# A reader-less product behind every stage of a recurrent scan on TensorE

## The diff under test

A seventh PSUM bank, `idle_bank`, is set up. After each stage's products, and after what `behind` places there, TensorE issues one more f16 product into that bank: 512 columns where the step has no `behind`, 256 where it has one (also in those steps whose `behind` issues nothing), and 512 behind the products of the conditioning vector, which is what the last argument 0 sets. Nothing reads the bank, nothing waits for these products, and they wait for nothing.

```diff
+IDLE_COLUMNS, BEHIND_COLUMNS = 512, 256
...
-        ada_bank, fill_bank = ps("ada_bank"), ps("fill_bank")
+        ada_bank, fill_bank, idle_bank = ps("ada_bank"), ps("fill_bank"), ps("idle_bank")
...
-            def one_step(t, behind=None):
+            def idle_products(columns):
+                for at in range(0, columns, 512):
+                    wide = min(512, columns - at)
+                    pe.matmul(idle_bank[:, 0:wide], w_hi[:, 0, 0, 0:P], w_hi[:, 0, 1, 0:wide], start=True, stop=True)
+
+            def one_step(t, behind=None, taken=BEHIND_COLUMNS):
                 for s in range(STAGES):
...
                     high_blocks((2, 3), (0, 1, 2, 3)).then_inc(s_mm, 1)
                     if behind is not None:
                         behind(s)
+                    idle_products(IDLE_COLUMNS if behind is None else IDLE_COLUMNS - taken)
...
             for m in range(ADA):
-                one_step(ADA_AT + m, lambda s: ada_part(m, s))
+                one_step(ADA_AT + m, lambda s: ada_part(m, s), 0)
```

## The computation

```
def _derivative(q, p, drive, coupling, bias):
    i_couple = jnp.tanh(q) @ coupling.T
    dq = q - q ** 3 / 3.0 - p + drive + i_couple + bias
    dp = EPSILON * (q + ALPHA - BETA * p)
    return (dq, dp)

def _rk4_step(q, p, drive, coupling, bias):
    dq1, dp1 = _derivative(q, p, drive, coupling, bias)
    dq2, dp2 = _derivative(q + 0.5 * DT * dq1, p + 0.5 * DT * dp1, drive, coupling, bias)
    dq3, dp3 = _derivative(q + 0.5 * DT * dq2, p + 0.5 * DT * dp2, drive, coupling, bias)
    dq4, dp4 = _derivative(q + DT * dq3, p + DT * dp3, drive, coupling, bias)
    q_next = q + DT / 6.0 * (dq1 + 2 * dq2 + 2 * dq3 + dq4)
    p_next = p + DT / 6.0 * (dp1 + 2 * dp2 + 2 * dp3 + dp4)
    ...
(_, _), q_trace_tbn = jax.lax.scan(scan_fn, (q0, p0), drive_tbn)
...
x = x + _L0_attn_ref(_L0_cond_ref(cond_2048, cond_2048, x, ...), L0_attn_Wqkv_w, L0_attn_Wqkv_b)
x = x + _L0_ffn_ref(_L0_cond2_ref(x, cond_2048, ...), ...)
```

## Where the time went without the edit

| what | value |
|---|---|
| time, median of 3 runs (lowest to highest) | 5296.73 us (5296.2 to 5300.87) |
| the profiled execution's own time | 5296.68 us |
| its span | 5294.9 us |
| PE, PEld (TensorE's matmuls and weight loads) busy | 85%, 71% |
| DVE (VectorE) busy | 79% |
| ACT (ScalarE), POOL (GpSimd) busy | 43%, 33% |
| granted TensorE clock, mean of the span (1 is 2.4 GHz, 0.50 is 1.2 GHz) | 0.701 |

### Its profile

The page is one execution under the profiler, slowest core; times in us unless marked ns, Lnnn a source line. Parts: engine busy times, 40 slices in busy tenths (PEclk is TensorE's granted clock), DMA queues, the critical chain, the costliest instruction groups (busy, mean ns, idle before and its releaser), DMA issues. The chain is left out here.

```text
span 5294.9 us, 213524 instructions
## 1 busy us (share of the span) xinstructions
PE 4524.0 (85%) x79177; PEld 3744.4 (71%) x79177; DVE 4172.0 (79%) x25401; ACT 2299.9 (43%) x10591; POOL 1725.2 (33%) x6044
## 2 busy tenths in 40 slices
PE   6898878878888788788787576899999999789899
PEld 5796666666666666666666465687777787568787
DVE  8999999999999999999999587677777777621123
ACT  4434433334334333343343565555555555432243
POOL 2444444444444444444443332232333222100000
PEclk5555555555555555555555788899999999899999
DMA  3000010010100100100001321222222222140221
GB/s 111 20 21 2 1 23 1 2 22 1 18 7 1 23 1 2 22 1 11 14 1 23 109 101 59 79 76 84 69 95 72 82 70 76 38 146 32 70 74 40
DMA packets 228443, 225.44 MB, mean 43 GB/s; under 512 B 81612, under 2 KB 151700, under 8 KB 227640
## 3 DMA queue, kind: packets, MB, share of 16 engines
q1 hardware_dynamic: 226416, 216.25, 13.5%
q0 software_dynamic: 448, 0.69, 0.1%
q10 hardware_dynamic: 904, 0.15, 0.0%
HBM read 160.37 MB, written 56.67 MB: 41 GB/s over the span
## 5 line engine op out<-in xcount | busy, mean ns | idle before, releaser
L411 PEld LDWEIGHTS bank<-tanh_parts,w_lo 128*128 128x128 f16 x32768 | 1037.6, 105 | 836.0 <-ACT tanh_parts L263 806.6
L263 ACT ACTIVATE tanh_parts<-ys 128x8 f16<-128x8 f32 x4096 | 858.9, 210 | 1735.9 <-DVE ys L543 1735.9
L411 PE MATMUL bank<-tanh_parts,w_lo 128*128 128x4 f16 x32768 | 1211.4, 169 | 447.5 <-ACT tanh_parts L263 305.3
L419 PE MATMUL bank<-tanh_parts,w_hi 128*128 128x8 f16 x32768 | 1180.0, 173 | 24.2 <-DVE tanh_parts L533 17.0
L419 PEld LDWEIGHTS bank<-tanh_parts,w_hi 128*128 128x128 f16 x32768 | 1037.3, 104 | 31.3 <-DVE tanh_parts L533 21.6
L543 DVE TENSOR_TENSOR_SCAN ys<-mix,bank 128x24 f32<-128x24 f32 x4096 | 823.9, 203 | 101.1 <-PE bank L419 33.7
L264 ACT ACTIVATE tanh_full<-ys 128x8 f32<-128x8 f32 x4096 | 804.6, 196 | 0.0
L533 DVE TENSOR_TENSOR tanh_parts<-tanh_full,tanh_parts 128x8 f16<-128x8 f32 x4096 | 646.3, 164 | 1.6 <-ACT tanh_full L264 1.1
L1383 POOL TENSOR_TENSOR t_w_qk<-t_raw_qk,t_w_qk 128x512 fp32r<-128x512 f32 x128 | 168.2, 1336 | 683.6 <-ACT t_w_qk L1547 683.6
L759 PE MATMUL t_bank<-t_x,t_w_qk 128*128 128x512 f32 x1536 | 361.5, 391 | 12.8 <-DVE t_x L1803 12.8
L759 PEld LDWEIGHTS t_bank<-t_x,t_w_qk 128*128 128x128 f32 x1536 | 290.1, 189 | 74.0 <-DVE t_x L1803 13.5
(11 more groups left out here) (210 smaller groups left out, 9271.4 us busy)
## 6 DMA issues: line engine op xcount, KB each, us to landing
t_raw_qk<-L_cond_qkv_w_dram SPq DMA_DIRECT2D x128, 256.0 KB, 3.2
t_raw_vo<-L_cond_qkv_w_dram SPq DMA_DIRECT2D x16, 1024.0 KB, 5.1
t_raw_vo<-L_cond_out_w_dram SPq DMA_DIRECT2D x16, 1024.0 KB, 5.1
n<-t_parts SPq DMA_DIRECT2D x14, 1024.0 KB, 6.6
u_t<-u_out SPq DMA_DIRECT2D x32, 256.0 KB, 2.7
swapped_t<-u_out SPq DMA_DIRECT2D x256, 32.0 KB, 1.9
u<-u_t SPq DMA_DIRECT2D x32, 256.0 KB, 2.6
swapped<-swapped_t SPq DMA_DIRECT2D x32, 256.0 KB, 2.9
```

Source lines behind the costliest of these rows:

```text
L263: act.activation(tanh_parts[:, u, at, :, 0], ys[:, s, at, :, 2], ACT.Tanh, scale=1.0 / SCALE).then_inc(s_th, 1)
L411: pe.matmul(sums[:, :, 2], w_lo[:, w_of, k, m * P:(m + 1) * P], tanh_parts[:, u, k, :, 0], start=(m % 2 == 0 and k == 0), stop=False, skip ...
L419: last = pe.matmul(sums[:, :, 1:3], w_hi[:, w_of, k, m * P:(m + 1) * P], tanh_parts[:, u, k], start=False, stop=(m % 2 == 1 and k == C - 1 ...
```

## Measured

Run time went up by 0.63%.

The changed kernel took 5331.4 us (median of 4 runs, 5328.55 to 5334.59), the kernel before 5297.36 us beside it: the ratio is 1.0063, with a 95% interval of 1.0046 to 1.0081. It is slower by 34 us.

A forecast was written before the change was run, and what follows sets the result against it. A closed loop of ScalarE, TensorE and VectorE, 1.36 us a stage, was taken to bound the scan, with VectorE capping the gain; two thirds of its 101.1 us idling, 65 us off, gave 5232 us, range 5130 to 5325.

The forecast's parts named there:

- The step that failed first: In the scan: added columns lift TensorE's granted clock from 0.50 to about 1.00 for most of its length.
- the term that priced it: VectorE's idling before its 4,096 scans, 101.1 us in all: two thirds of it would go, 65 us off.
- The named way to the other side: Clock stays 0.50, product and weight load overrun by 0.03 us in about 1,660 stages: about 5,345 us; slower overall 0.24.

## Review

### Why the prediction was wrong

The prediction was a gain of 65 us, to 5232 us, through a higher TensorE clock; measured was a loss of 34 us, to 5331.4 us.

**The main cause of the measured time: 96 stages in which the hole was already full.** In the 24 steps that multiply the conditioning vector, the new product of 512 columns came behind two products that alone filled the hole, TensorE's free time of 0.48 us between the last product of one stage and the first of the next. Those stages went from 1.35 to 1.71 us, and the stretch from 130.9 to 162.6 us: 31.7 of the 34 us. With the product taken away there and left everywhere else the kernel took 5299.16 us, ratio 1.0003 to the kernel before, with an interval from 0.9994 to 1.0013; with the product there alone it took 5337.25 us, ratio 1.0074, interval 1.0057 to 1.0091; with 256 columns there alone the stretch grew by 12.0 us instead of 31.8. So it is the excess over the hole that costs. These two kernels with products in that stretch alone took some 10 and 6 us more than the stretch explains. That excess lies in stalls that every kernel here has once in a chunk: TensorE's waits for nothing that the profile shows are 41.1 us with the 512 columns and 37.1 with the 256, against 30.5 before.

**The step that failed first: that the added columns would lift the scan to full clock.** The prediction's evidence for it was a stretch behind the scan where products of 256 columns run back to back at a granted clock of 1.00. The scan with one long product among 32 short ones is another load: it stayed at 0.50, the 1.2 GHz level, throughout. With two products of 512 columns a stage, and TensorE busy for 150.00 of 150 us in the profile, it was still 0.50, and the kernel took 5861.99 us. With eight such products a stage it rose (0.99 in the window), and those take 1.7 us at full clock where 0.48 us are free.

**The size of what a full clock would give was about right, but not by the term that priced it.** The prediction expected the short products to lose only some ns each, about 0.06 us a stage in TensorE, and VectorE to let two thirds of its 101.1 us of idling go, 65 us. In the run with eight products of 512 columns behind the stages without other work, a step just behind them, with the load of the kernel before but still at full clock, took 5.29 us, and four stages at half clock, once it had fallen, 5.45. Its second and third stages, laid beside the same stages of a step at half clock, are 0.04 us shorter (1.31 against 1.35), its last 0.02; the first is 0.06 shorter, but it began late, behind the eight products, and may not count in full. That is 0.14 to 0.16 us a step, some 70 to 80 us over 512 steps: an estimate from one step and a clock that no kernel here kept without paying more for it. The short products did as expected: a low set of 16 with its loads goes from 0.45 us at half clock to 0.42, a high set from 0.42 to 0.40, which is 25 ns for each product. The Trainium skill, in "TensorE: Matmul & The Clock Gate", section "Back-to-back issue gap", puts a floor of about 25 ns under a product of 64 columns or fewer at full clock, and this trace agrees with its 25 ns. VectorE's idling, however, did not go: in three of these stages it was idle for 0.09 of 3.99 us at full clock and for 0.10 of 4.09 at half. It was its busy time that shrank, by 0.09 us, with the same 35 instructions. So the nearness of 65 us to this estimate is luck in part.

**The hole was right for most stages, and one kind of stage was left out.** The prediction had 0.48 us free between two stages, and 0.41 us for 512 columns at half clock: "it just fits". It did: a stage without other work went from 1.36 to 1.37 us, with about 0.42 us for the product. But the sum priced the hole by one kind of stage, the plain one. That the change puts the full 512 columns behind the conditioning vector's products too stood in the diff. A stage of that stretch in the trace of the kernel before shows TensorE's weight loads running through the whole hole, up to the loads of the next low products:

```profile
302.40 0.50 PEld L362 LDWEIGHTS ada_bank<-condT,xT 128*128 128x128 f32 x2
...
302.89 0.18 PEld L411 LDWEIGHTS bank<-tanh_parts,w_lo 128*128 128x128 f16 x4
```

These weights are f32 where the scan's are f16, and two such products hold TensorE for 0.43 us in the kernel after (302.28 to 302.71), 0.21 us each, where one of the scan's takes 0.028. The Trainium skill, in the same page, section "Weight-path perf modes — Fast Weight Load (FWL) and DoubleRow", says that the fast weight load is on for 128 weights of a type other than f32. The slower pace fits that, but no run here shows it to be the cause: one f32 load lasts 290 to 333 ns and one of the scan's f16 loads 104, yet the new product's f16 load lasts 291 ns too where it stands behind the f32 ones.

**The named way to the other side had the clock right and the place wrong.** It put 0.03 us on each of some 1,660 stages, about 50 us and 5,345 us. The measured time, 5331.4, is near it by chance: nearly all of the loss is 0.33 us (31.7 over 96) on each of 96 stages, and the others pay nothing that could be measured.

**What stays open.** The kernel after has 35.4 us more in its scan and 31.7 in the stretch. Of the other 4 us about 1 is in the stalls named above (waits of 31.4 us against 30.5); the rest is within what the run without the stretch's products allows (0.9994 to 1.0013) and was not traced to a cause. What the stalls come from, and why their lengths differ, is open too. Nothing between two and eight products of 512 columns a stage was run.

### What to carry to other kernels

Before work is put into a free stretch of an engine, measure that stretch in every kind of step that gets the work, not in the commonest one; the few unrolled steps that already carry something there can decide the whole result. A product added to raise TensorE's clock is worth only what the clock is seen to do: read the granted clock of a stretch with the same mix of long and short products, since a TensorE that is busy all the time in the profile can run at half clock. And before that, price the full clock: here it would have taken some 0.04 us off a stage of 1.36, by the one step that ran at it, because the short products hardly get shorter.

### What the runs showed of the hardware that was not expected

TensorE can be gapless in the profile and stay at the 1.2 GHz level: with 32 short products and two of 512 columns in a stage of 1.70 us it was busy for 150.00 of 150 us at a granted clock of 0.50. With eight of them the clock was 0.99, and after they ended it stayed at the full level for some 2.5 to 6 us, up to four stages of the ordinary load, before it fell to 0.50.

The short products with 128x128 f16 weights depend little on the clock: a set of 16 takes 0.42 to 0.45 us at 0.50 and 0.40 to 0.42 us at 1.00, while a product of 256 columns goes from 0.37 to 0.27 us.

The recorded length of a weight load need not be its own: an f16 load of 128x128 weights lasts 104 ns elsewhere in the scan and 291 ns behind the f32 products of the conditioning vector.
